# Cross attention: products of probabilities and values in two blocks of eight heads instead of four blocks of four

**Profiler page.** How to read it: one execution, slowest core, us unless ns; L and a number is a source line. 1 busy time by engine, 2 the same in 40 slices (tenths; PEclk the granted TensorE clock), 3 DMA queues, 4 the chain that set the end, 5 groups by cost and what they waited for, 6 DMA issues and landing times. The chain is left out here.

```text
span 1753.5 us, 36393 instructions
## 1 busy us (share of the span) xinstructions
PE 1531.2 (87%) x12020; PEld 1161.2 (66%) x12020; DVE 1346.2 (77%) x3289; ACT 1199.1 (68%) x3064; POOL 1081.3 (62%) x1410
## 2 busy tenths in 40 slices
PE   5999997599999778648999999999999999998565
PEld 3666665477777567636777777777777777776232
DVE  4777773768787658758888888888888988875685
ACT  4778784355555467448878778877877877875585
POOL 2444544156777647577767767767777776750387
PEclk9999999799999979969999999999999999999655
DMA  8200000053243100000000000000000000000000
GB/s 195 65 2 2 2 2 2 1 106 97 91 103 94 43 1 1 1 1 1 1 2 1 1 2 1 1 2 2 1 1 2 1 2 1 2 2 1 6 22 23
DMA packets 39496, 38.94 MB, mean 22 GB/s; under 512 B 7016, under 2 KB 27472, under 8 KB 39184
## 3 DMA queue, kind: packets, MB, share of 16 engines
q1 hardware_dynamic: 39312, 36.63, 8.0%
HBM read 34.38 MB, written 2.23 MB: 21 GB/s over the span
## 5 line engine op out<-in xcount | busy, mean ns | idle before, releaser
L1457 ACT ACTIVATE e_prob<-psum,e_neg_max 128x256 f32<-128x256 f32 x512 | 235.9, 473 | 161.6 <-DVE e_neg_max L1345 161.6
L1285 POOL TENSOR_TENSOR e_rs<-e_ssm,minus_half 128x8 f32<-128x8 f32 x192 | 330.6, 1722 | 16.0
L1499 PE MATMUL psum<-e_w_part,e_nT_part 128*128 128x512 f32 x960 | 292.4, 425 | 9.4 <-ACT e_v L1487 2.6
L812 POOL TENSOR_TENSOR c_hid_part<-wg,c_hid_part 128x512 fp32r<-128x512 f32 x112 | 166.2, 1502 | 91.8 <-ACT c_hid_part L871 91.8
L1345 DVE TENSOR_REDUCE e_neg_max<-psum 128x2 f32<-128x512 f32 x256 | 163.7, 681 | 74.5 <-PE psum L1543 72.2
L1283 POOL TENSOR_SCALAR e_ssm<-e_ss 128x8 f32<-128x8 f32 x192 | 73.8, 384 | 193.7 <-DVE e_ss L1365 193.7
L1499 PEld LDWEIGHTS psum<-e_w_part,e_nT_part 128*128 128x128 f32 x960 | 164.7, 193 | 40.4 <-ACT e_v L1487 12.4
L1560 PE MATMUL psum<-ident,e_prob 128*128 128x128 f32 x1024 | 161.8, 281 | 7.7 <-DVE e_probT L1351 7.7
L367 ACT ACTIVATE a_prob<-psum,a_neg_max 128x128 f32<-128x128 f32 x512 | 139.9, 393 | 19.1 <-DVE a_neg_max L303 19.1
L1359 DVE TENSOR_SCALAR e_prob<-e_prob,e_rden 128x256 f32<-128x256 f32 x512 | 146.1, 349 | 4.5
L1543 PE MATMUL psum<-e_kT,e_qT 64*128 64x256 f32 x1024 | 146.1, 404 | 0.0
(11 more groups left out here) (265 smaller groups left out, 3747.3 us busy)
## 6 DMA issues: line engine op xcount, KB each, us to landing
c_wide<-comb_rows SPq DMA_DIRECT2D x32, 256.0 KB, 3.4
c_wide<-comb_rows SPq DMA_DIRECT2D x16, 224.0 KB, 3.0
c_wide<-comb_rows SPq DMA_DIRECT2D x16, 192.0 KB, 3.1
c_wide<-comb_rows SPq DMA_DIRECT2D x16, 160.0 KB, 3.0
ctx_tok<-in_ctx SPq DMA_DIRECT2D x4, 512.0 KB, 6.9
c_wide<-comb_rows SPq DMA_DIRECT2D x16, 128.0 KB, 3.2
out_dram<-f_xo SPq DMA_DIRECT2D x32, 64.0 KB, 1.6
x_tok<-in_x SPq DMA_DIRECT2D x4, 448.0 KB, 6.9
```

Source lines behind the costliest of these rows:

```text
L812: nc.gpsimd.tensor_tensor(hidp[1][:, n % PARTS], hid[:, n % RING], hidp[0][:, n % PARTS].bitcast(F32), ALU.subtract).then_inc(hl_s, 1)
L1285: nc.gpsimd.tensor_tensor(rs[:, c], ssm[:, c], K.half[:, 0:8], ALU.pow).then_inc(rs_s, 1)
L1457: last = nc.scalar.activation(prob[:, b4, h], score[odd][:, 256 * n:256 * n + 256], ACT.Exp, bias=neg_max[:, b4, h:h + 1], accum_out=den[: ...
L1499: last = nc.tensor.matmul(dst, nTp[m][:, i % 4, src], w_p[n][:, c0:c0 + 512], start=(k == 0), stop=(k == 2))
```

**Timings so far.**

| | before |
|---|---|
| median of 3 runs | 1757.49 us (1756.15 to 1758.22) |
| the profiled execution's own time | 1755.3 us |
| its span in the trace | 1753.5 us |
| PE busy | 1531.2 us (87%) |
| VectorE (DVE) busy | 1346.2 us (77%) |
| ScalarE (ACT) busy | 1199.1 us (68%) |
| GpSimd (POOL) busy | 1081.3 us (62%) |
| value products (L1517), matmuls | 2048, 140.7 us |

**Reference program.**

```python
xn, ln = layernorm(x, ...), layernorm(latents, ...)
q = (ln @ Wq)
kv = jnp.concatenate([xn @ Wkv, ln @ Wkv], axis=1)
qn, kn = rmsnorm(q, qn_g) * scale, rmsnorm(k, kn_g)
sim = jnp.einsum('bhid,bhjd->bhij', qn, kn)
attn = jax.nn.softmax(sim, axis=-1)
out = jnp.einsum('bhij,bhjd->bhid', attn, v)
return out.transpose(0, 2, 1, 3).reshape(b, m, h * d) @ Wout + bout
```

**Patch.** On TensorE the value products stood in every even step, four heads each: heads of slots 6 and 7 of the element before in step 0, slots 0 and 1 in step 2, slots 2 and 3 in step 4, slots 4 and 5 in step 6. Now slots 0 to 3 stand in step 4 and slots 4 to 7 in step 0 of the next turn; steps 2 and 6 have none. Waits, buffers and the other engines' code are as they were.

```diff
-                    if s % 2 == 0:
+                    if s % 4 == 0:
                         i, b = (i5, b5) if s else (i6, b6)
                         if live(i, NB):
-                            values(i, b, (s - 2) % 8)
-                            values(i, b, (s - 1) % 8)
+                            for n in range(4):
+                                values(i, b, (s - 4) % 8 + n)
```

**Forecast.** The prediction took TensorE to set the pace. Step 2's +0.87 us and step 6's +0.25 made about +1.1 us an element, +28 us over 25 to 28 of 32: 1783 us, 8 times in 10 between 1765 and 1797.

**Outcome.** The kernel now needs 3.1% more time.

| | before | after |
|---|---|---|
| median | 1756.82 us (4 runs) | 1811.43 us (1806.54 to 1813.28, 4 runs) |
| ratio | | 1.0307, 95% interval 1.0294 to 1.032 |
| the profiled execution's own time, and its span | 1755.3, 1753.5 us | 1806.54, 1804.8 us |
| PE, DVE, ACT busy | 1531.2, 1346.2, 1199.1 us | 1527.3, 1348.3, 1203.8 us |

What follows compares the result with a forecast made beforehand.

Steps and rivals of the forecast that it cites:

- TensorE sets the pace: In the cross attention TensorE bounds the time, busy 48.88 of 50 us at full granted clock, with DVE and ACT close behind.
- The block that leaves step 2 uncovers a wait of the same length: In step 2 nothing in the DVE and ACT chain starts earlier without the block, so PE waits 1.02 us more.
- The longer block costs 0.87 us where it goes, the edge of a block is saved: In steps 4 and 0, 16 added instructions cost 0.87 us; joining blocks saves the edge of about 0.15 us.
- In step 6 TensorE gains 1.02 us and loses only 0.4: Step 6: PE gains 1.02 us, loses about 0.4 to DVE's probability copy, pays 0.87 in step 0: +0.25 us.
- 25 to 28 of 32 elements count fully, +28 us: Some ramp elements lack the cost of about +1.1 us an element, so 25 to 28 of 32 pay it: +28 us.
- The other side, 1748 us: DVE and ACT run ahead in longer steps 0 and 4; saved edges give 10 us; faster by over 0.2%: chance 0.10.

**Why the prediction came to half of the measured cost.**

The main cause of the 54.6 us: in steps 2 and 6 TensorE's products of probabilities and values had been done while VectorE and ScalarE worked off chains that release TensorE again, so there they cost nothing. Moved ahead of the transposes of steps 4 and 0, which start those chains, each block costs the full 0.88 us by which it lengthens the block it joins, and nothing comes back: 1.75 us a turn (26.05 to 27.80), some 30 times.

- *TensorE sets the pace.* This frame was wrong. It was read from 48.88 busy us in 50. With half of the products in steps 2 and 6 left out of the kernel before (0.44 us a block), the time changed by a factor of 0.9988 and the turn stayed 26.05 us. The Trainium skill, in "Perfetto Trace Analysis", section "Identifying the Most-Contended Engine", says that matmul busy time is not a good measure of how close TensorE is to its limit, that the share of peak arithmetic and the busy share of its weight loads are to be used, and that for VectorE the occupancy counts. This case agrees: matmuls showed 48.88 busy us of 50 and less work for TensorE gained nothing, while weight loads took 38.03 us and VectorE was busy 44.12.
- *The block that leaves step 2 uncovers a wait of the same length.* Right, with its chain of score reduction, exponentials and value copy, which begins even earlier, with VectorE's copy in step 0. TensorE waits there 0.34 us for VectorE's copy and 0.60 for ScalarE's, and steps 2 and 3 take 6.24 us after 6.25. With ScalarE's value copy put between the exponentials the changed kernel took 24 us less.
- *The longer block costs 0.87 us where it goes, the edge of a block is saved.* Right. The block of 32 instructions takes 1213.47 - 1211.57 = 1.90 us, two of 16 take 2.04, and steps 4+5 and 0+1 grew by 0.88 each.
- *In step 6 TensorE gains 1.02 us and loses only 0.4.* This is the step that failed: it lost all of it. The forecast put VectorE's copy behind its two reductions, but counted from the scores: 0.4 comes out if VectorE begins the reductions as soon as the scores are ready. It comes to them 0.6 us after (the scores end at 1219.46, the reductions begin at 1220.06 in the kernel before), since it works without a gap from its copy in step 4 to its copy in step 6, 6.02 us in both kernels. So an element costs 0.88 + 0.88 and not 0.87 + 0.25. With the block of step 6 moved alone the kernel took 1784.54 us, 27 more than before, where the prediction's sum had 8. With VectorE's copy ahead of its reductions in step 6, the changed kernel took 12 us less.
- *25 to 28 of 32 elements count fully, +28 us.* Slightly too few: 26 regular turns grew by 45.4 us, and the turns that fill and drain the pipeline pay as well, 7.3 us (one that fills it grew from 23.92 to 24.79 us). Together that is 30 turns' worth. With the forecast 1.12 us an element 30 would have made 34 us, so the error in step 6 is the larger one.
- *The other side, 1748 us:* the engines would run ahead in the longer steps. VectorE can't: in steps 0 and 4 it waits 1.20 us for the transposes behind the long block, where it had waited 0.33.

A value block is not free everywhere between a chain's two ends. With the blocks moved to just behind the transposes of steps 4 and 0 the kernel took 1838.91 us, 27 more than the changed kernel. There they delay the transposes of keys and queries that VectorE takes in the middle of its chain (it waits 1.28 us for the keys), which costs 0.47 us a turn, and TensorE's waits of 1.12 and 0.60 us are followed in 13 of 26 turns by some 3 us at a granted clock of 0.50, which cost 1.6 us each.

Open: why the clock fell in these 13 turns and not in the other 13, with the same waits.

**What to carry to other kernels.**

In a pipeline of engines with fixed orders, take the time between two marks, the instruction that starts another engine's chain and the one that this chain releases. Follow the other engine from one to the other: if it has no gap, work between the marks is free and work ahead of the first is paid in full, whatever the busy share of the engine says. The work between the marks must itself delay nothing that the other engine takes on its way. When a block is moved, check this for each step that it leaves, and see whether the other engine is really waiting at the point from which you count.

**What the runs showed of the hardware.**

In the kernel after, TensorE's granted clock stayed at 1.00, the level of 2.4 GHz, from 1000 to 1500 us, although it was idle in short waits for 8% of the time (458.38 busy us of 500; 488.70 before). Its waits in steps 2 and 3 were 0.34 and 0.60 us.

With the blocks behind the transposes its waits there were 1.12 and 0.60 us, and in 13 of 26 turns the clock then fell to 0.50, the level of 1.2 GHz: in one turn from about 1229.3 to 1232.7 us, during which TensorE was busy without a gap. Its transposes of four blocks took 1.04 us there instead of 0.60, its score products 2.08 instead of 1.13.

In the kernels before and after, two single turns were 0.2 to 0.3 us longer in steps 2+3 (6.51 and 6.46 us for 6.25 in the kernel before, from 1049 and from 1284 us). The first has VectorE's chain late: an instruction ahead of the score reductions starts 0.20 us late (at 1051.26), with nothing in the profile that released it. It is the same before and after, and fits a distance that VectorE sets.
